# Moving the final stores of an attention and mixture-of-depths layer behind GpSimd's product, one per iteration, and giving GpSimd seven more heads per batch

**Profile.** The page is one execution under the profiler, slowest core; times in us unless marked ns, Lnnn a source line. Parts: engine busy times, 40 slices in busy tenths (PEclk is TensorE's granted clock), DMA queues, the critical chain, the costliest instruction groups (busy, mean ns, idle before and its releaser), DMA issues. The chain is left out here.

```text
span 899.0 us, 14823 instructions
## 1 busy us (share of the span) xinstructions
PE 802.5 (89%) x4363; PEld 581.4 (65%) x4363; DVE 772.7 (86%) x871; ACT 659.7 (73%) x2932; POOL 672.2 (75%) x349
## 2 busy tenths in 40 slices
PE   6598888778999998999899999999899998989893
PEld 3276666556667865787567765777567865775652
DVE  7999999999998999899989998899988998893100
ACT  2568876767897789878997797868887887865331
POOL 4468887998887888887888888787887888733602
PEclk9999998999999999999999997999799997999997
DMA  2300000110001101010111011110110100011200
GB/s 65 114 12 24 24 25 24 36 59 25 24 24 34 51 24 54 31 48 24 36 48 51 24 35 42 36 54 13 36 48 27 46 31 34 29 34 42 65 7 23
DMA packets 30328, 33.43 MB, mean 37 GB/s; under 512 B 4850, under 2 KB 27488, under 8 KB 30248
## 3 DMA queue, kind: packets, MB, share of 16 engines
q1 hardware_dynamic: 24874, 23.22, 8.3%
q0 software_dynamic: 4608, 8.48, 2.7%
q10 hardware_dynamic: 766, 0.79, 0.3%
HBM read 15.61 MB, written 21.10 MB: 41 GB/s over the span
## 5 line engine op out<-in xcount | busy, mean ns | idle before, releaser
L619 POOL TENSOR_TENSOR qk_prod<-q_sb,kv_sb 128x3584 f32<-128x3584 f32 (+3 forms) x64 | 489.6, 7650 | 24.2 <-ACT kv_sb L461 16.6
L491 ACT ACTIVATE expo<-logits,neg_max 128x16 f32<-128x16 f32 x1024 | 298.6, 294 | 6.7 <-DVE neg_max L705 6.4
L722 DVE TENSOR_TENSOR pv_prod<-psD,kv_sb 128x2048 f32<-128x2048 f32 x128 | 287.3, 2286 | 2.2
L336 PE MATMUL psO<-ident,pv_prod 128*128 128x128 f32 x2048 | 253.2, 284 | 36.2 <-DVE pv_prod L722 36.2
L702 DVE TENSOR_REDUCE logits<-qk_prod 128x256 f32<-128x4096 f32 x64 | 282.6, 4416 | 1.7 <-ACT expo L491 0.7
L336 PEld LDWEIGHTS psO<-ident,pv_prod 128*128 128x128 f32 x2048 | 241.0, 147 | 61.8 <-issue 52.1
L491 ACT ACTIVATION_READ_ACCUMULATOR expo<-logits,neg_max 128x1 f32 x1024 | 192.9, 188 | 0.0
L562 POOL TENSOR_TENSOR row_sb<-var,minus_half 128x2 f32<-128x2 f32 x64 | 45.6, 712 | 114.4 <-DVE var L739 114.2
L385 PE MATMUL psF<-chosenT,w_sb 128*128 128x512 f32 x256 | 126.4, 641 | 2.0 <-ACT chosenT L541 1.8
L396 PE MATMUL psF<-w_sb,hidT 128*128 128x256 f32 x512 | 119.1, 386 | 0.0
L396 PEld LDWEIGHTS psF<-w_sb,hidT 128*128 128x128 f32 x512 | 94.6, 190 | 15.4
(11 more groups left out here) (108 smaller groups left out, 857.3 us busy)
## 6 DMA issues: line engine op xcount, KB each, us to landing
xT_sb<-xT SPq DMA_DIRECT2D x64, 128.0 KB, 2.1
out<-out_sb SPq DMA_DIRECT2D x64, 128.0 KB, 2.1
chosen_x<-chosen_dram SPq DMA_DIRECT2D x32, 130.0 KB, 2.7
w_sb<-W SPq DMA_DIRECT2D x2, 1024.0 KB, 6.3
chosen_dram<-row_sb,route POOLq DMA_INDIRECT x64, 2.4
out<-plus_sb,target POOLq DMA_INDIRECT x32, 2.4
wq_sb<-Wq ACTq DMA_DIRECT2D x1, 257.0 KB, 3.3
wout_sb<-Wout ACTq DMA_DIRECT2D x1, 256.0 KB, 4.6
```

The costliest lines, as they stand in the source:

```text
L336: mm = pe.matmul(psO[:, a * P:(a + 1) * P], pv_prod[:, g * D + a * P:g * D + (a + 1) * P], ident[:], start=(g == 0 and a == 0), stop=(g == ...
L491: e = nc.scalar.activation(expo[:, u, h * H:(h + 1) * H], logits[:, u, h * H:(h + 1) * H], ACT.Exp, bias=neg_max[:, u, h:h + 1], accum_out ...
L619: pool.tensor_tensor(products(T, 0, hp), heads(q_sb[:, T % QR, 0:hp * DH], 0, hp), keys(T, 0, hp), ALU.mult).then_inc(qk_pool, 1)
L722: dve.tensor_tensor(pv_prod[:, g0 * D:g1 * D].rearrange("p (g h d) -> p g h d", g=HALF, h=H), weight[:, g0:g1, :].unsqueeze(3).broadcast_t ...
```

**Starting point.**

- median of 3 runs: 905.91 us (901.23 to 907.75)
- the profiled execution: 900.85 us, span 899.0 us
- mean granted TensorE clock: 0.957
- PE busy: 802.5 us (89%)
- DVE busy: 772.7 us (86%)
- POOL busy: 672.2 us (75%)
- ACT busy: 659.7 us (73%)
- GpSimd's product, L619, x64: 489.6 us, mean 7650 ns
- indirect stores, L584, x64: 65.3 us, mean 1020 ns

**Reference program.**

```python
q = x @ Wq + bq;  kv = (x @ Wdown + bdown) @ Wup + bup      # rope left out: it turns q and k of a token alike, so their products stay
k, v = jnp.split(kv.reshape(B, T, H, 2 * Dh), 2, axis=-1)
att = jax.nn.softmax(jnp.einsum('bthd,btgd->bthg', q, k) / sqrt(Dh), axis=-1)
x = layernorm(x + jnp.einsum('bthg,btgd->bthd', att, v).reshape(B, T, D) @ Wout + bout)
top_scores, top_idx = jax.lax.top_k(x @ w_router, S // 2)    # per sequence
processed = gelu(x[top_idx] @ W1 + b1) @ W2 + b2
x = layernorm(x.at[top_idx].add(sigmoid(top_scores) * processed))
```

**Change tried.** Final stores of a usual batch go from two per iteration at r+16 and r+17 to one per iteration at r+13 to r+16, where no scatters are; the norm before them is done in two halves, at r+13 and r+15. In each iteration the final stores are issued behind GpSimd's product. `pool_heads` leaves VectorE one head for two stores, and one for a route: a two-scatter iteration leaves one head, the one with the route two, and one with a single put none. Over a usual batch VectorE's heads go from twelve to five.

```diff
-                 "hidden": slots(hidden, r + 6, 2), "rows": slots(rows, r + 10, 1), "norm": {r + 15: rows},
-                 "put": slots(rows, r + 16, 2)}
+                 "hidden": slots(hidden, r + 6, 2), "rows": slots(rows, r + 10, 1), "norm": {r + 13: rows[0:2], r + 15: rows[2:4]},
+                 "put": slots(rows, r + 13, 1)}
...
     def pool_heads(i):
 
+        if i < 4:
+            return H - 6
         moves = len(due("scatter", i)) + len(due("put", i))
-        return H - 6 if i < 4 else H - min(moves, 4)
+        return H - max(0, min(moves, 4) - 1) - len(due_batch("route", i))
...
+                T = tile(i, 1)
+                if T is not None:
+                    hp = pool_heads(i)
+                    pool.wait_ge(q_copied, T + 1)
+                    pool.wait_ge(kv_copied, T + 1)
+                    wait(pool, logits_ready, T - 1)
+                    pool.tensor_tensor(products(T, 0, hp), heads(q_sb[:, T % QR, 0:hp * DH], 0, hp), keys(T, 0, hp),
+                                       ALU.mult).then_inc(qk_pool, 1)
                 for b, s in due("put", i):
                     if s == 0:
                         pool.wait_ge(targeted, b + 1)
...
                     pool.indirect_dma_start(out, bass.IndirectOffsetOnAxis(target[:, b % 2, s:s + 1], 0),
                                             plus_sb[:, s, :], None).then_inc(put_done[s], 16)
-                T = tile(i, 1)
-                if T is not None:
-                    hp = pool_heads(i)
...
-                    pool.tensor_tensor(products(T, 0, hp), heads(q_sb[:, T % QR, 0:hp * DH], 0, hp), keys(T, 0, hp),
-                                       ALU.mult).then_inc(qk_pool, 1)
```

More of the change, by code:

```diff
@@ L612, in _ @@
                                             plus_sb[:, s, :], None).then_inc(put_done[s], 16)
-                T = tile(i, 1)
-                if T is not None:
-                    hp = pool_heads(i)
-                    pool.wait_ge(q_copied, T + 1)
-                    pool.wait_ge(kv_copied, T + 1)
-                    wait(pool, logits_ready, T - 1)
-                    pool.tensor_tensor(products(T, 0, hp), heads(q_sb[:, T % QR, 0:hp * DH], 0, hp), keys(T, 0, hp),
-                                       ALU.mult).then_inc(qk_pool, 1)
         @block.vector
```

**Outcome.** The edit saved 1.3% of the run time.

The kernel after takes 892.55 us (890.19 to 894.95), the kernel before, run beside it, 904.04 us: a ratio of 0.9869, with an interval of 0.9835 to 0.9903. It is faster by 1.3%, some 11.5 us. In the two profiled executions the span falls from 899.0 to 889.8 us, by 9.2 us; the profiled execution of the kernel before, 900.85 us, was one of the faster ones.

The account below looks back on a forecast made before the run. It took the TensorE–ScalarE ring as the slower one over a batch; of VectorE's 2.25 us, 0.3 to 0.8 us per batch come through, 2 to 4 us over some six batches, giving 902.5 us, range 897.5 to 907.5.

Parts of the forecast that it names:

- VectorE stops 2.5 to 3.1 us per batch for TensorE's rows: Steady part: VectorE, otherwise busy nearly without a gap, stops 2.5 to 3.1 us once per batch for TensorE's FFN rows.
- the 2.25 us that VectorE saves per batch: VectorE per batch: seven heads fewer, 0.9 + 0.54 + 3 x 0.27 us; some 12 us in all if VectorE set the end.
- the 0.3 to 0.8 forecast: Saving behind VectorE's stop, where it reads TensorE's next rows: 0.3 to 0.8 us per batch can come through.
- the forecast of 2 to 4 us: Whole gain from 0.3 to 0.8 us per batch over some six batches, a little more near the last tiles.
- The strongest rival: Iterations with scatters: GpSimd's longer products end late, about 1.5 us per batch beyond the slack, 915 us; slower chance 0.08.
- the ring of TensorE and ScalarE: Steady part: over a whole batch the TensorE–ScalarE pair is slower than VectorE, which arrives early.

**Why the prediction was wrong.**

It forecast 902.5 us, with a range of 897.5 to 907.5 and three chances in four for a change within 1%. Measured were 892.55 us, 1.3% faster.

**The main cause.** TensorE kept its clock. Once per batch, at r+8, in the middle of the hidden layer, it waited for a copy that ScalarE makes behind the scaling of the second norm. Before, this wait was 2.40 us, and in three of five batches of the profiled execution the granted clock then fell from 1.00 to 0.50 for some 10 us, and the batch took 102.2 instead of 98.8 us. The change splits the norm, so that the wait is 1.60 us, and in its profiled execution the clock fell in one batch of five. Splitting the norm alone, with heads and stores as before, took 895.04 us against 904.27. Filling 1.73 us of the wait with useless matmuls in the unchanged kernel took 892.06 us, with the clock at full level in all five batches.

**What held: VectorE's heads count for little.** The prediction read that VectorE stops 2.5 to 3.1 us per batch for TensorE's rows, so that TensorE and ScalarE, which wait for each other in a ring, set the pace and most of the 2.25 us that VectorE saves per batch only makes that stop longer. That held: in two batches that no fall of the clock lengthened VectorE was busy 2.1 us less per batch, the stop grew by 1.0 us per batch, waits of VectorE for ScalarE took up most of the rest, and the batch became shorter by 0.25 us, a little under the 0.3 to 0.8 forecast. With the heads and the order of the stores changed but the norm left whole, the kernel took 901.33 us against 904.27, so the forecast of 2 to 4 us fits this part of the change. Only some 1.5 us of it are accounted for (an estimate, six times 0.25 us); the other 1.4 us are not explained, and the interval of that ratio (0.9935 to 0.9990) is wide.

**What held: GpSimd has the room.** The strongest rival was that GpSimd's longer products end too late and the kernel takes 915 us. GpSimd's product grew by 20 us in all, yet the idle time of VectorE ahead of its sums of products was 1.6 us over the whole kernel, and between 300 and 600 us GpSimd itself still waited 18.5 us for VectorE's variances (33.0 before).

**The step that failed.** "So 0.3 to 0.8 us per batch can come through, over some six batches 2 to 4 us" priced only heads and stores, and took the pace of the ring of TensorE and ScalarE as given. The same text had named this ring as the slower one, but it put at nothing, without a reason, the part of the diff that acts on it: the norm, 1.70 us of ScalarE's time in one iteration, half of which moves two iterations ahead. It also took TensorE's rate as constant, while the page before shows three 7s in the granted clock of the second half ahead of the last slice, each a drop at this same wait that cost some 3.5 us. The runs showed what this left out: the split of the norm alone is worth 9.2 us (904.27 to 895.04). In the two traces, from the first of these waits to the output of tile 61, the three drops are gone and one of 2.1 us is new, together 8.4 us; with 1.0 us from shorter batches it is 9.4 us.

**What to carry to other kernels.**

When the profile shows that one ring of engines sets the pace, price first what a change does to that ring, even where it is a side line of the diff. A wait of TensorE can cost more than its own length: look at the granted clock behind each wait that recurs, and compare the matmuls after it with the same ones in another batch. If the clock falls there, shortening the wait, moving other work ahead of it, or even filling it with useless matmuls can pay, as it did here (904.27 to 892.06 us).

**What the runs showed of the hardware.**

- A wait of 2.40 us was followed by a fall of the granted clock in three of five batches (the kernel before) and in all five (heads and stores moved, norm whole); a wait of 1.60 us in one of five (after) and two of five (norm split alone); with 0.84 us left idle it was none of five. The work around the wait is the same in every batch, so the length of the wait doesn't settle it alone. What decides it in a given batch stays open.
- A drop cost 3.4 to 3.6 us in the kernel before and about 2.1 us in the kernel after, as the low clock lasted longer or shorter (some 10 us and some 7 us): eight hidden-layer matmul records took 6.26 us in the one and 4.94 us in the other, against 3.68 us at the full clock.
- The spread of the runs was smaller where no drop was seen: 899.85 to 909.1 us in 13 runs of the kernel before, 891.58 to 893.34 us in four with the wait filled. That the drops make the spread is likely but not shown, as each kernel has one trace.
- Between 20 and 220 us, where VectorE sets the pace (busy 196.3 of the 200 us in the kernel before) and TensorE waits for it (33.9 us), the mean granted clock is 0.86 to 0.94 in the five traces. There traces of the same code differ: from tile 9's output to tile 17's it was 94.09 us in the kernel before and 96.41 us with the filler, which acts only later. A difference of 2 us between two single traces means nothing unless its place is known.
- Each switch of ScalarE between exponentials and GELU shows a table load of 1.28 us, two per iteration of the hidden layer. The Trainium skill, "ScalarE: Activation LUTs", section "What ACT_TABLE_LOAD costs", gives about 1283 ns for the load, which agrees. The same section adds about 1380 ns of drain for every switch; that isn't seen here, where the scaling ends at 531.26 us, the load runs from 531.28 to 532.56 us and the first exponential starts at 532.57 us.
